# A decoder layer on one core: GpSimd takes the context split, the second norm and its high part

## The chip, the core and the metric

The kernel runs on one core of one Trainium2 chip. The metric is the device time of one execution in microseconds (us), as the median of repeated runs; lower is better. In the profile PE is TensorE (PEld its weight loads), DVE is VectorE, ACT is ScalarE, POOL is GpSimd, and SP the engine that issues most transfers. SPq and ACTq are rows in which an engine issues transfers.

## What is computed

One pre-norm decoder layer on x of shape (4, 256, 256), with a context of the same shape. Cut to what matters:

```python
x = x + self_attention(layernorm(x), w_qkv, w_o)       # 16 heads of 16, causal
x = x + cross_attention(layernorm(x), ctx, ctx)        # 8 heads; queries, keys, values as given, no weights
x = x + ffn(layernorm(x), w1, b1, w2, b2)

def bit_linear(x, w, b, dim_in):                       # ffn: bit_linear, gelu, bit_linear
    x_norm = x / sqrt(mean(x * x) + 1e-6) * dim_in ** -0.5
    scale = 127.0 / clip(max(abs(x_norm)), 1e-5)
    x_q = clip(round(x_norm * scale), -128, 127) / scale
    w_q = sign(w) * mean(abs(w))
    return einsum('bsd,od->bso', x_q, w_q) + b
```

## The kernel before

Everything stays in SBUF. The attention is cut into 16 units: units 0 to 7 are self attention (batch b = u // 2, head half c = u % 2, eight heads each), units 8 to 15 are cross attention (four heads each). Precision near float32 comes from splits: a self query or key is the sum of three bfloat16 parts (hi, mid, lo) that are stacked by transfers into 96 rows of `own_st`, so that one matmul forms all products. The cross queries `y2` and the context `ctx_raw` are split in two parts of type float32r (hi, lo), stacked in `early_st` and `late_st`; the queries go through a scratch tensor in HBM.

The engines run in program order, tied by semaphores. What stands where comes from one list of steps, which `plan` makes from the tables `PLACES` (a slot and a point for each kind of step), `LAST` (the order of the tail, slot 16) and `FILLS` (how many idle matmuls PE puts ahead of a step to stay busy). Each engine walks the list and takes from a step what is its own. A step `("head", u, i)` is: PE makes the transposed scores of head i of unit u (L1205) and the scores of head i of unit u + 1 (L1178, with the causal mask added at L1184); DVE reduces the latter to maxima (L948 self, L951 cross); ACT takes the exponential (L740); in self units POOL zeroes the future, two heads at a time (`causal`, L538). Maxima are split on POOL (`split_max`, L624), turned by PE into a row (L1143) and written by ACT (L750). `values` multiplies the probabilities with v (L1254); in a self unit its first step waits until all four masks of that unit are done.

Steps that this case speaks of:

- `restack` (L400): six transfers each for queries and keys of a batch; for batch 0 once per head half. Those of the first half count up `q_first` and `k_first`.
- `first_norm` and `norm1`: statistics of x (L874) and first norm (L892) on DVE. `norm1(b + 1)` stands inside step `("k", b)`.
- `norm2`: DVE normalises into y2 (L892, twice 128x256) and casts it to `y2_hi` (L1007); POOL subtracts for `y2_lo` (L655); SP stores both (step `store2`) and stacks them (step `q2`).
- `ctx_hi` on ACT (L821), `ctx_lo` on DVE (L1014): the two parts of the context.
- `turn1`, `up`, `gelu`, `peak`, `round`, `turn2`, `down`: the feed-forward of one half batch (b, c). `turn1` turns the codes and, through `alpha_inv`, three columns that carry 1/alpha; `up` (L1302, L1304, L1306) adds the bias by a product of `alpha_st` (3 rows) and `b1_st` (3 rows), float32r, in two matmuls of 256 columns (L1304) per 512 columns. `turn2` turns the rounded codes by ACT copies (L786), `down` multiplies by w2.
- `floor1`, `floor2`, `inverse_alpha`: scalars per row on POOL.

```python
rest, mid, lo = {"q": (q_rest, q_mid, q_lo), "k": (k_rest, k_mid, k_lo)}[name]
pool.tensor_copy(mid[:], rest[:]).then_inc(s[name + "_mid_ready"], 1)
pool.tensor_tensor(lo[:], rest[:], mid[:], ALU.subtract).then_inc(s[name + "_lo_ready"], 1)
```

Of the kernel before, what the change touches and what calls it, by code (L numbers as in the profile page):

```python
# [36 lines left out]
class Unit:  # L37
# [16 lines left out]
    "v_w": (-1, -2), "own v": (-1, -1), "self max 0": (-1, 5.95), "self max 1": (0, 1.65), "xt": (-3, -0.55),  # L54
    "q": (-3, 6.55), "k": (-2, -1.7), "v": (-2, 8.55), "first xt": (-1, 0.3), "first q": (0, -2),
    "first k": (0, 4.75), "first v": (-2, 8.7), "self value 0": (0, 1.5), "self value 1": (-6, 1.8),
    "self value 2": (4, 5.35), "self value 3": (2, 5.95), "cross value 0": (1, 5.25),
    "cross value 1": (-2, 1.65), "cross value 2": (6, 1.85), "cross value 3": (-7, 5.6),
    "self sums": (-2, -0.05), "cross sums": (3, 1.8), "cross max 0": (-1, 4.2), "cross max 1": (-1, 5.85),
    "den": (2, 1.45), "spread": (2, 3.65), "cross den": (2, -1.4), "cross spread": (2, 1.55), "proj": (3, 10),  # L60
    "norm2": (4, 5.15), "store2": (4, 4.95), "q2": (-3, 5.35), "ctx_hi": (-4, 6.25), "ctx_lo": (-3, 9.5),
    "ctx_t": (-1, -0.3), "k2": (-2, 4.55), "norm3": (3, -1.7), "codes": (3, -0.4), "alpha1": (3, -0.65),
    "turn1": (3, 5.25), "up": (3, 9.85), "gelu": (3, 9.55), "peak": (4, 4.8), "round": (4, 4.85),
# [1347 lines left out]
```

## Time and profile before

| | us |
|---|---|
| median of 3 runs | 209.31 |
| lowest, highest | 209.23, 211.04 |
| the profiled execution | 209.97 |
| its span, first to last instruction | 208.2 |

The profiled execution is 1.77 us longer than its span, and 0.66 us above the median. Self attention runs to about 110 us of the span, the cross units with the feed-forward among them to about 182 us, and the tail, the rest of the feed-forward, to the end.

### The profile page before, as it was taken

Reading aid. Unit: us, or ns where it says so; the run is one execution under the profiler, and the core shown is the slowest. Engines: PE = TensorE matmul, PEld = TensorE weight load, DVE = VectorE, ACT = ScalarE, POOL = GpSimd, SP = SyncE. Lnnn points to the kernel's source line nnn. Section 1 sums busy time; section 2 is a strip of 40 time slices with the busy share of each in tenths; the row PEclk is TensorE's granted clock in tenths of the full one; section 3 lists DMA queues with packets and bytes.
Section 4 is the critical chain, followed back from the end, with each engine's and each line's share of the span. In section 5 each row is a group of like instructions: output and inputs, shape, how many; then the busy total and the mean of one; then the engine's idle time right before and its main releaser. Section 6 shows DMA issues by size and latency. Waiting matters only on the chain.

```text
span 208.2 us, 4615 instructions
## 1 busy us (share of the span) xinstructions
PE 182.2 (88%) x1642; PEld 128.6 (62%) x1642; DVE 147.9 (71%) x362; ACT 152.7 (73%) x272; POOL 90.7 (44%) x199
## 2 busy tenths in 40 slices
PE   7597849789899999989799988998799989988974
PEld 5475528568687877777577766554555555454653
DVE  2449873644869698668839779968949883888571
ACT  6631265587589678888898847799997998748862
POOL 4621242613953487444631214625334343537570
PEclk9999996999999999999999999999999999999999
DMA  5962345561660174580573696510000000100002
GB/s 160 335 185 76 91 84 146 136 221 50 180 168 9 47 205 136 164 190 3 186 224 97 219 239 158 151 51 3 0 0 30 0 0 3 50 2 28 27 0 76
DMA packets 19894, 21.50 MB, mean 103 GB/s; under 512 B 2536, under 2 KB 15512, under 8 KB 19864
## 3 DMA queue, kind: packets, MB, share of 16 engines
q1 hardware_dynamic: 19440, 21.02, 35.5%
q8 instruction: 13, 0.21, 0.5%
q10 hardware_dynamic: 432, 0.20, 0.4%
q14 instruction: 9, 0.07, 0.1%
HBM read 8.52 MB, written 3.15 MB: 56 GB/s over the span
## 4 chain that ended last, share of the span: by engine, by line
PE 47%; DVE 24%; ACT 12%; issue 8%; DMA 2%; POOL 2%; ACTq 1%; SPq 1%; DVEq 0%
PE ps_g L1131 15%; PE ps_v L1254 8%; PE ps_t L1205 6%; PE ps_g L1121 6%; PE ps_s L1178 5%; DVE mx L951 4%; PE ps_s L1184 3%; DVE stats L874 3%; DMA xs<-in_x 2%; DVE mx L948 2%; ACT L740 2%; ACT L775 2%; PE ps_g L1143 2%; DVE sc L1042 2%; DVE y L892 2%
## 5 line engine op out<-in xcount | busy, mean ns | idle before, releaser
L740 ACT ACTIVATE probs<-ps_t 128x384 f32<-128x384 f32 (+1 forms) x96 | 46.4, 533 | 5.2 <-PE ps_t L1205 4.6
L948 DVE TENSOR_REDUCE mx<-ps_s 128x3 f32<-128x384 f32 x64 | 33.0, 551 | 9.8 <-PE ps_s L1184 9.6
L538 POOL TENSOR_SCALAR_AFFINE_SELECT probs<-probs 128x512 f32<-128x512 f32 x32 | 20.4, 643 | 11.4 <-ACT probs L740 11.2
L750 ACT ACTIVATE own_st<-ps_g 8x1024 bf16<-8x1024 f32 x16 | 16.2, 1011 | 11.7 <-PE ps_g L1143 11.6
L545 POOL TENSOR_TENSOR rstd<-var_e,root 128x2 f32<-128x2 f32 (+1 forms) x16 | 10.1, 631 | 33.6 <-DVE var_e L887 20.4
L1205 PE MATMUL ps_t<-own_st 104*128 104x256 bf16 (+1 forms) x128 | 21.5, 251 | 2.9 <-issue 2.9
L1178 PE MATMUL ps_s<-own_st 96*128 96x256 bf16 (+1 forms) x128 | 21.6, 250 | 2.2 <-DVE mx L948 2.0
L951 DVE TENSOR_REDUCE mx<-ps_s 128x2 fp32r<-128x512 f32 x32 | 20.7, 681 | 3.5 <-PE ps_s L1178 3.5
L1184 PE MATMUL ps_s<-mask,identb 128*128 128x256 bf16 x64 | 17.9, 280 | 0.0
L1131 PE MATMUL ps_g<-x_t,wqkv_t 128*128 128x256 f32 x64 | 15.5, 386 | 1.1 <-DVE x_t L914 1.1
L1254 PE MATMUL ps_v<-probs,v_one 128*32 128x256 f32 (+1 forms) x256 | 14.6, 334 | 2.0 <-POOL probs L538 2.0
L1205 PEld LDWEIGHTS ps_t<-own_st 104*128 104x128 bf16 x128 | 10.9, 100 | 7.5 <-issue 5.1
L1131 PEld LDWEIGHTS ps_g<-x_t,wqkv_t 128*128 128x128 f32 x64 | 11.9, 196 | 2.7 <-DVE x_t L914 1.3
L874 DVE BATCH_NORM_STATS2 stats<-xs 128x6 f32<-128x256 f32 x24 | 9.4, 422 | 5.4 <-DMA xs<-in_x 5.0
L1178 PEld LDWEIGHTS ps_s<-own_st 96*128 96x128 bf16 x128 | 9.5, 99 | 5.2 <-DVE mx L948 3.6
L624 POOL CAST mx_part<-mx 128x8 bf16<-128x8 f32 x16 | 4.3, 267 | 18.2 <-DVE mx L956 18.0
L1205 PE MATMUL ps_t<-late_st 97*128 97x256 f32 x32 | 7.8, 324 | 3.7 <-ACT w_attn L775 1.4
L786 ACT ACTIVATE h_t<-ps_g 128x512 bf16<-128x512 f32 x16 | 8.9, 602 | 2.1 <-PE ps_g L1121 1.8
L1254 PEld LDWEIGHTS ps_v<-probs,v_one 128*32 128x32 f32 x256 | 6.3, 108 | 6.3 <-POOL probs L538 2.5
L758 ACT ACTIVATE summed<-ps_v 128x512 f32<-128x512 f32 x16 | 9.5, 596 | 0.7 <-PE ps_v L1254 0.5
L1341 PE MATMUL ps_t<-ones 128*128 128x256 bf16 x50 | 8.8, 311 | 1.0 <-POOL ones L509 1.0
L1254 PE MATMUL ps_v<-probs,ones 128*32 128x256 f32 x128 | 9.4, 388 | 0.0
(150 smaller groups left out, 461.1 us busy)
## 6 DMA issues: line engine op xcount, KB each, us to landing
w_raw<-in_L_ffn_w SPq DMA_DIRECT2D x2, 1024.0 KB, 6.6
early_st<-scratch SPq DMA_DIRECT2D x6, 256.0 KB, 4.2
late_st<-scratch SPq DMA_DIRECT2D x6, 256.0 KB, 4.0
own_st<-q_hi SPq DMA_DIRECT2D x9, 128.0 KB, 2.4
own_st<-k_hi SPq DMA_DIRECT2D x9, 128.0 KB, 2.4
xs<-in_x SPq DMA_DIRECT2D x4, 256.0 KB, 5.1
ctx_raw<-in_ctx SPq DMA_DIRECT2D x8, 128.0 KB, 2.5
scratch<-y_hi SPq DMA_DIRECT2D x4, 256.0 KB, 2.7
```

The costliest lines, as they stand in the source:

```text
L538: pool.affine_select(out=p, in_=p, compare_op=ALU.is_ge, fill=0.0, base=0, pattern=[[0, 2], [0, C], [1, P]], channel_multiplier=-1).then_i ...
L740: act.activation(prob(un, i), src, ACT.Exp, scale=SCALE1 if un.kind == "self" else SCALE2).then_inc(s["exp_done"], 1)
L750: act.activation(row(un, j), maxima, ACT.Copy, scale=-1.0).then_inc(gen_free[k % 2], 1)
L874: return dve.bn_stats(stats[:, l, b, c, :], xs[:, b, c, :])
L948: dve.tensor_reduce(mx[:, un.u % 2, i, :], tile[:, P:512].rearrange("p (n k) -> p n k", n=3), AX.X, ALU.max).then_inc(s["s_free"], 1)
L951: dve.tensor_reduce(mx2[:, un.u % 2, i, :], tile.rearrange("p (m n) -> p m n", m=2), AX.X, ALU.max).then_inc(s["s_free"], 1)
L1121: last = pe.transpose(tile[0:rows, at:at + P], src, idn[:])
L1131: last = pe.matmul(tile[:, a:e], lhs, rhs, start=(j == 0), stop=(j == len(terms) - 1))
L1178: last = pe.matmul(tile[:, m * 256 + few:(m + 1) * 256], q[0:MAXROW, m * P:(m + 1) * P], k[0:MAXROW, 0:256 - few], start=(m == 1), stop=(u ...
L1184: last = pe.matmul(diagonal, identb[:], mask[:], start=False, stop=True, skip_group_check=True)
L1205: last = pe.matmul(tile[:, a + few:a + 256], k[0:rows, n * P:(n + 1) * P], q[0:rows, few:], start=True, stop=True)
L1254: last = pe.matmul(ps_v[32 * g:32 * g + 32, a:o + 256], lhs, rhs, start=(n == 0), stop=(n == 1))
```

## The change

1. POOL makes both parts of the context (`high_context`, `low_context`), which ACT and DVE made.
2. POOL makes the second norm and its high part (`y2`, `y2_hi`) beside the low part that it had.
3. The bias product of `up`: six bfloat16 rows in place of three float32r rows, one matmul of 512 columns in place of two of 256. `inverse_alpha` has two more small steps for it, `split_bias` three more, SP three more small transfers.
4. `floor1` and `floor2` are a square root (`pow` with 0.5) in place of a product with the inverse root; the factor 1e-5 is moved into scales.
5. The statistics of batches 2 and 3 and the first norm have steps of their own (`stats`, `y1`) in the list.
6. For batch 0, first half, the two transfers of the keys' mid part go out from ACT's queue.
7. In the last batch `round` runs in two halves of 512 columns, and `turn2` waits for its half; in all batches `down` waits for its first four turned blocks, then for the other four.
8. `PLACES`, `LAST` and `FILLS` have other numbers, and a table `MOVED` shifts single steps.

```diff
@@
+    "stats 2": (-1, -0.2), "stats 3": (-1, 3.4), "first y1": (-1, -1.4), "y1": (-4, 3.01), "v_w": (-1, -1),
...
+MOVED = {
+    ('sums', 1): (0, -0.3), ('sums', 10): (0, 2), ('gelu', 1, 1): (0, -0.6), ('turn2', 1, 0): (0, 0),
...
+        later, further = MOVED.get(step, (0, 0))
+        u, point = u + later, point + further
...
-                    restack(sp, b, "k", 0, ("mid", "lo"))
+                    restack(sp, b, "k", 0, ("lo",))
...
-                r = rstd[:, 2, b, c:c + 1]
-                pool.wait_ge(s["rstd_ready"], l_seq[(2, b, c)])
-                pool.tensor_scalar(v[:, 3], var_e[:, 2, b, c:c + 1], r, EPS_Q, ALU.mult,
-                                   ALU.mult).then_inc(s["floor1_ready"], 1)
+                n = l_seq[(2, b, c)]
+                pool.wait_ge(s["var_ready"], n)
+                pool.tensor_tensor(v[:, 3], var_e[:, 2, b, c:c + 1], half[:, 0:1], ALU.pow).then_inc(s["floor1_ready"], 1)
...
-                link(pool.tensor_copy(alpha_inv[:, c, 0:2], v[:, 0].to_broadcast([P, 2])))
-                pool.tensor_tensor(alpha_inv[:, c, 2:3], v[:, 0], alpha_inv[:, c, 0:1].bitcast(F32),
+                link(pool.tensor_copy(alpha_inv[:, c, 0:3], v[:, 0].to_broadcast([P, 3])))
+                link(pool.tensor_tensor(v[:, 0], v[:, 0], alpha_inv[:, c, 0:1], ALU.subtract))
+                link(pool.tensor_copy(alpha_inv[:, c, 3:5], v[:, 0].to_broadcast([P, 2])))
+                pool.tensor_tensor(alpha_inv[:, c, 5:6], v[:, 0], alpha_inv[:, c, 3:4],
                                    ALU.subtract).then_inc(s["alpha_inv_ready"], 1)
...
+            def high_context(b):
+
+                pool.wait_ge(s["ctx_in"][b], 32)
+                if b >= 2:
+                    pool.wait_ge(s["k2_in"][b - 2], 48)
+                pool.tensor_copy(ctx_hi[:, b % 2], ctx_raw[:, b % 2]).then_inc(s["ctx_hi_ready"], 1)
+
+            def low_context(b):
+
+                pool.wait_ge(s["ctx_hi_ready"], b + 1)
+                pool.tensor_tensor(ctx_lo[:, b % 2], ctx_raw[:, b % 2], ctx_hi[:, b % 2].bitcast(F32),
+                                   ALU.subtract).then_inc(s["ctx_lo_ready"], 1)
...
                     if name == "norm2":
+                        pool.wait_ge(s["rstd_ready"], l_seq[(1, b, 0)])
+                        if b >= 1:
+                            pool.wait_ge(s["y2_lo_ready"], b)
+                            pool.wait_ge(s["y2_out"][b - 1], 32)
+                        for c in range(C):
+                            last = pool.tensor_scalar(y2[:, c, :], xs[:, b, c, :], mv[:, 1, b, c, 0:1],
+                                                      rstd[:, 1, b, c:c + 1], ALU.subtract, ALU.mult)
+                        link(last)
+                        pool.tensor_copy(y2_hi[:], y2[:]).then_inc(s["y2_hi_ready"], 1)
                         pool.wait_ge(s["y2_hi_ready"], b + 1)
...
-                    if step[2] == 0:
-                        restack(act, b, "k", 0, ("hi",))
+                    restack(act, b, "k", 0, ("hi", "mid")[step[2]:step[2] + 1])
...
-                dve.tensor_scalar(hid_of(b, c), hid_of(b, c), sc[:, b, 12, c:c + 1], ROUND, ALU.mult,
-                                  ALU.add).then_inc(s["round2_done"], 1)
+                for a, e in halves(b):
+                    dve.tensor_scalar(hid_of(b, c)[:, a:e], hid_of(b, c)[:, a:e], sc[:, b, 12, c:c + 1], ROUND, ALU.mult,
+                                      ALU.add).then_inc(s["round2_done"], 1)
...
-                        for a in (0, 256):
-                            pe.matmul(tile[:, a:a + 256], alpha_st[:, c, :], b1_st[:, i * 512 + a:i * 512 + a + 256],
-                                      start=False, stop=False, skip_group_check=True)
+                        pe.matmul(tile, alpha_st[:, c, :], b1_st[:, of], start=False, stop=False)
...
-                    products(step, 0, [(0, D, [(h_t[:, c, j, :], w2_t[:, j, :]) for j in range(J)])])
+                    k, tile = gen(step)
+                    wait_gen_free(pe, k)
+                    for j in range(J):
+                        if j % 4 == 0:
+                            wait_gen_done(pe, ("turn2", b, c), j // 4)
+                        last = pe.matmul(tile[:, 0:D], h_t[:, c, j, :], w2_t[:, j, :], start=(j == 0), stop=(j == J - 1))
+                    last.then_inc(gen_full[k % 2], 1)
```

Where the order moves, in three places. The first is SP at the start, batch 0, first half: the parts of q and k go into `own_st`; before:

```order
L400 DMA own_st<-q_mid 16x8x256 [waits q_mid_ready]
L400 DMA own_st<-q_mid 16x8x256
L400 DMA own_st<-q_lo 16x8x256 [waits q_lo_ready]
L400 DMA own_st<-k_mid 16x8x256 [waits k_mid_ready]
L400 DMA own_st<-k_mid 16x8x256
L400 DMA own_st<-k_lo 16x8x256 [waits k_lo_ready]
L400 DMA own_st<-q_hi 16x8x256 [waits q_hi_ready,k_first]
```

and now on SP:

```order
L445 DMA own_st<-q_mid 16x8x256 [waits q_mid_ready]
L445 DMA own_st<-q_mid 16x8x256
L445 DMA own_st<-q_lo 16x8x256 [waits q_lo_ready]
L445 DMA own_st<-k_lo 16x8x256 [waits k_lo_ready]
L445 DMA own_st<-q_hi 16x8x256 [waits q_hi_ready,k_first]
```

and on ACT, behind the high parts of the second half (L794, L795) and ahead of the evacuation of the turned v weights (L779):

```order
L794 ACTIVATE q_hi<-ps_g 128x256 [waits gen_full0]
L795 ACTIVATE k_hi<-ps_g 128x256
L445 DMA own_st<-k_mid 16x8x256 [waits k_mid_ready]
L445 DMA own_st<-k_mid 16x8x256
L779 ACTIVATE wqkv_t<-ps_g 128x2x256 [waits gen_full1]
```

The two k_mid transfers have left SP's queue; k_lo, and with it the second half's stacks, stand two issues earlier.

The second place is DVE in unit 0, around the keys of batch 1 (`k_rest`) and the first norm of batch 2 (`y`); before:

```order
L948 TENSOR_REDUCE mx<-ps_s 128x3 [waits s_full]
L922 TENSOR_TENSOR k_rest<-ps_g,k_hi 128x512 [waits k_lo_ready,k_hi_ready,gen_full0]
L892 TENSOR_SCALAR y<-xs,mv,rstd 128x256 [waits rstd_ready,gen_free1]
L892 TENSOR_SCALAR y<-xs,mv,rstd 128x256
L948 TENSOR_REDUCE mx<-ps_s 128x3 [waits s_full] x3
L956 TENSOR_TENSOR mx<-mx 128x4 [waits s_free]
```

and now (L1013 is the maximum, L987 `k_rest`, L957 the norm, L1021 the join of maxima):

```order
L1013 TENSOR_REDUCE mx<-ps_s 128x3 [waits s_full] x3
L957 TENSOR_SCALAR y<-xs,mv,rstd 128x256 [waits rstd_ready,gen_free1]
L957 TENSOR_SCALAR y<-xs,mv,rstd 128x256
L1013 TENSOR_REDUCE mx<-ps_s 128x3 [waits s_full]
L1021 TENSOR_TENSOR mx<-mx 128x4 [waits s_free]
L987 TENSOR_TENSOR k_rest<-ps_g,k_hi 128x512 [waits k_lo_ready,k_hi_ready,gen_full0]
L1013 TENSOR_REDUCE mx<-ps_s 128x3 [waits s_full] x4
```

The norm no longer follows `k_rest` directly; one maximum and the join stand between them, and the norm comes first.

The third place is POOL in unit 4, from the last but one mask to the first of unit 5; before:

```order
L538 AFFINE_SELECT probs<-probs 128x2x256 [waits exp_done] x2
L655 TENSOR_TENSOR y_lo<-y,y_hi 128x512 [waits y2_hi_ready]
L624 CAST mx_part<-mx 128x4x2 [waits mx_ready]
L625 TENSOR_TENSOR mx_part<-mx,mx_part 128x4x2 [waits pool_step]
L538 AFFINE_SELECT probs<-probs 128x2x256 [waits exp_done]
L559 CAST b_part<-b_raw 128x8 [waits b1_in]
L561 TENSOR_TENSOR b_part<-b_raw,b_part 128x8 [waits b1_split]
L538 AFFINE_SELECT probs<-probs 128x2x256 [waits exp_done]
```

and now (L584 is the mask, L724 the norm, L727 the high and L729 the low part, L674 `ctx_hi`):

```order
L584 AFFINE_SELECT probs<-probs 128x2x256 [waits exp_done] x2
L724 TENSOR_SCALAR y<-xs,mv,rstd 128x256 [waits rstd_ready]
L724 TENSOR_SCALAR y<-xs,mv,rstd 128x256
L727 CAST y_hi<-y 128x512 [waits pool_step]
L729 TENSOR_TENSOR y_lo<-y,y_hi 128x512 [waits y2_hi_ready]
L687 CAST mx_part<-mx 128x4x2 [waits mx_ready]
L688 TENSOR_TENSOR mx_part<-mx,mx_part 128x4x2 [waits pool_step]
L584 AFFINE_SELECT probs<-probs 128x2x256 [waits exp_done]
L674 CAST ctx_hi<-ctx_raw 128x512 [waits ctx_in0]
L674 CAST ctx_hi<-ctx_raw 128x512 [waits ctx_in1]
```

Between the second and the last mask of unit 4 there were one big step and a pair of small ones; now there are three big steps more in that place (two halves of the norm and a cast), and two casts of the context follow the last mask.

## Rows read from the trace of the kernel before

**Rows 1.** The page's first part: busy time of each engine.

```profile
PE 182.2 (88%) x1642; PEld 128.6 (62%) x1642; DVE 147.9 (71%) x362; ACT 152.7 (73%) x272; POOL 90.7 (44%) x199
```

**Rows 2.** By stretch: length; busy PE, PEld, DVE, ACT, POOL; clock, DMA, GB/s.

```profile
20.00:40.00 20.00, 14.90 (x104) 11.06 (x103) 14.27 (x32) 10.45 (x18) 7.62 (x15) 0.91 0.41 103
...
140.00:160.00 20.00, 17.20 (x150) 10.88 (x142) 15.89 (x39) 18.49 (x33) 8.06 (x19) 1.00 0.03 9
...
74.00:83.00 9.00, 9.00 (x104) 6.91 (x106) 8.00 (x19) 7.97 (x17) 7.33 (x15) 1.00 0.57 160
```

**Rows 3.** Timeline of the start: the first head stacks, then PE.

```profile
12.59 1.99 ACTq L400 DMA_DIRECT2D own_st<-k_hi  x3
...
14.90 0.38 ACT L721 ACTIVATE k_hi<-ps_g 128x256 bf16<-128x256 f32 x1
...
16.25 1.24 SPq L400 DMA_DIRECT2D own_st<-k_mid  x2
...
17.54 0.60 SPq L400 DMA_DIRECT2D own_st<-k_lo  x1
...
19.59 1.83 SPq L400 DMA_DIRECT2D own_st<-q_hi  x3
...
29.71 0.33 PE L1205 MATMUL ps_t<-own_st 104*128 104x256 bf16 x2 [2.88 <-issue]
```

**Rows 4.** Timeline of PE, three waits in the self stage (in brackets).

```profile
39.09 0.34 PE L1178 MATMUL ps_s<-own_st 96*128 96x256 bf16 x2 [1.50 <-DVE mx L948]
...
55.13 0.64 PE L1254 MATMUL ps_v<-probs,v_one 128*32 128x256 f32 x8 [0.99 <-POOL probs L538]
...
101.73 0.64 PE L1254 MATMUL ps_v<-probs,v_one 128*32 128x256 f32 x8 [1.04 <-POOL probs L538]
```

**Rows 5.** The chain: VectorE's normalising steps on it (start, us, what).

```profile
37.54 1.02 DVE y L892 x2
...
97.16 1.12 DVE y L892 x2
...
98.31 0.43 DVE y_hi L1007
...
127.41 0.66 DVE y L892 x2
```

**Rows 6.** Timeline of POOL around the second norm's low part.

```profile
78.27 1.28 POOL L538 TENSOR_SCALAR_AFFINE_SELECT probs<-probs 128x512 f32<-128x512 f32 x2
...
80.23 1.26 POOL L655 TENSOR_TENSOR y_lo<-y,y_hi 128x512 fp32r<-128x512 f32 x1 [0.69 <-DVE y_hi L1007]
...
98.82 1.27 POOL L655 TENSOR_TENSOR y_lo<-y,y_hi 128x512 fp32r<-128x512 f32 x1 [0.69 <-DVE y_hi L1007]
```

**Rows 7.** Groups by form: out<-in, count | busy us, mean ns | idle before.

```profile
L1014 DVE TENSOR_TENSOR ctx_lo<-ctx_raw,ctx_hi 128x512 fp32r<-128x512 f32 x4 | 2.7, 682 | 0.0
...
L655 POOL TENSOR_TENSOR y_lo<-y,y_hi 128x512 fp32r<-128x512 f32 x4 | 5.5, 1378 | 6.2 <-DVE y_hi L1007 6.2
...
L608 POOL TENSOR_TENSOR xs<-xs,b_all 128x256 f32<-128x256 f32 x8 | 8.0, 1002 | 0.0
...
L615 POOL CAST k_mid<-k_rest 128x512 bf16<-128x512 f32 x3 | 2.0, 665 | 2.6 <-DVE k_rest L922 2.6
...
L571 POOL CAST alpha_inv<-sc 128x2 fp32r<-128x2 f32 x8 | 1.5, 186 | 0.5
```

**Rows 8.** The longest waits: ACT for the up products.

```profile
ACT L775 <- PE ps_t L1306: 3.4, 3, 1.9
```

**Rows 9.** The chain through the tail.

```profile
192.48 0.22 PE ps_t L1302
...
192.70 0.43 PE ps_t L1304 x2
...
200.56 0.61 ACT h_t L786
...
201.31 1.03 PE ps_g L1131 x8
```

More of the change, by code:

```diff
@@ L53 @@
 PLACES = {
[L54 to L63, printed above, removed]
[4 rows of a table removed]
-}
@@ new lines @@
+    "self value 3": (2, 5.95), "cross value 0": (2, 5.25), "cross value 1": (-2, 1.65),
+    "cross value 2": (7, 1.7), "cross value 3": (-7, 5.6), "self sums": (-1, -2), "cross sums": (3, 1.8),
+    "cross max 0": (-1, 3.75), "cross max 1": (-1, 6.85), "den": (2, 1.15), "spread": (2, 3.35),
+    "cross den": (2, -1), "cross spread": (2, 1.55), "proj": (3, 9.85), "norm2": (4, 5.55),
+    "store2": (4, 4.95), "q2": (-2, 5.9), "ctx_hi": (-4, 7.8), "ctx_lo": (-3, 10), "ctx_t": (-1, -2),
+    "k2": (-2, 4.85), "norm3": (3, -2), "codes": (3, -2), "alpha1": (3, 0), "turn1": (3, 5.25), "up": (3, 10),
@@ L136, in plan @@
             place(2 * b, "first v", "v", b)
+        if b >= 2:
+            place(0, f"stats {b}", "stats", b)
+        if b >= 1:
+            place(0 if b == 1 else 2 * b, "first y1" if b == 1 else "y1", "y1", b)
         if b >= 2:
@@ L194, in decoder @@
     t_of = {use: t for t, use in enumerate(t_use)}
-    l_seq = {(0, b, 0): b + 1 for b in range(B)}
+    l_seq = {(0, 0, 0): 1, (0, 1, 0): 2}
     for step in steps_in_order:
+        if step[0] == "stats":
+            l_seq[(0, step[1], 0)] = len(l_seq) + 1
         if step[0] == "proj":
@@ L368, in stack_tiles, with halves @@
             return tiles
+        def halves(b):
+            return ((0, INNER // 2), (INNER // 2, INNER)) if b == B - 1 else ((0, INNER),)
         def row(un, j):
@@ L511, in _ @@
             pool.memset(root[:], -0.5)
+            pool.memset(half[:], 0.5)
             pool.memset(minus_one[:], -1.0)
@@ L634, in _ @@
             pool.wait_ge(s["cross_ones_ready"], 1)
-            for b in range(2, B):
-                inverse_root(0, b)
             for u in sorted(slots):
@@ L1084, in _ @@
                     low(b, "k")
-                    if b + 1 < B:
-                        norm1(b + 1)
                 if name == "qk":
                     first_low(step[2])
-                if name == "qk" and step[2] == 1:
-                    norm1(1)
-                    for later in range(2, B):
-                        first_norm(later)
+                if name == "stats":
+                    first_norm(b)
+                if name == "y1":
+                    norm1(b)
                 if name == "proj":
                     proj(b)
-                if name == "norm2":
-                    norm2(b)
-                if name == "ctx_lo":
-                    split_context(b)
                 if name == "norm3":
```

138 lines of the change are left out of this document (78 added, 60 removed), and 13 rows, old and new, of tables (MOVED, PLACES).

## The prediction

> **What bounds the kernel now.** I read the busy shares first [rows 1]. PE is busy for 182.2 of 208.2 us and idle for 26.0; no other engine is over 73%. POOL, which takes on work here, is at 44%. The stretches [rows 2] then show that the share hides places: from 74 to 83 us PE is busy all 9.00 us, DVE 8.00, and POOL already 7.33, since self units 4 and 5 carry masks, maxima and the last key split on it. From 140 to 160 us ACT is busiest (18.49 of 20), PE has 17.20. From 20 to 40 us nothing is full (PE 14.90). So PE's own work bounds most of the self stage, ACT with PE the late cross units, and chains bound the start and the tail. The waits of PE [rows 4] and the chain [rows 5, 9] say what to price.
>
> **The start.** Transfers go out one after another. SP issues the two k_mid at 16.25 for 1.24 us and k_lo only at 17.54; the second half's stacks begin at 19.59, after all of k's first half has landed, and PE gets its data at 29.71, after 2.88 us of waiting [rows 3]. The change moves k_mid to ACT's queue, where one issue takes 1.99 / 3 = 0.66 us [rows 3]. ACT has its last high part done at 14.90 + 0.38 = 15.3 [rows 3], so k_mid is out at about 16.6, and SP's k_lo at 16.25 + 0.60 = 16.9. The later of the two lands about 1.0 us before today's k_lo (out at 18.1). SP then issues the same row of stacks from about 18.6, and PE starts 1.0 earlier: **-1.0**. Behind the two issues on ACT stands the copy of the turned v weights; it comes 1.3 us later. PE's v product waits for it, and the scores behind it wait today for the landing at 19.59; a product that ends by then costs nothing, so nothing is charged. The statistics of batch 3 also leave the place ahead of the first maxima, but SP, not DVE, ends this stretch, so: 0.
>
> **The stall at 37 us.** PE waits 1.50 us for a maximum [rows 4], because DVE runs `k_rest` and then both halves of the norm, 1.02 us [rows 5], while the ring of two score tiles is full. In the new order the norm stands ahead of the join and `k_rest`, so the two blocks are apart. Some 0.7 to 1.0 goes: **-0.8**. The 0.99 us at 55.13 [rows 4] is a mask behind the query split on POOL, 0.665 (the same cast) plus the subtraction; the step "q" now stands three heads earlier in the unit, away from the mask that PE waits for: **-0.8**.
>
> **POOL's new work.** One `norm2` was a subtraction; it becomes norm, norm, cast, subtraction. The trace shows no norm on POOL. Its ends: a one-input cast of 128x512 takes 0.665, so half of that, 0.33, below; a two-input operation on 128x256 takes 1.00 above [rows 7]. The norm reads one tile and two columns, which is nearer to the cast, but does two operations: I take 0.55. The block is 2 x 0.55 + 0.65 + 1.27 + two links of 0.1 = 3.2 us. Before, from the end of the masks (78.27 + 1.28 = 79.55) to the end of y_lo (81.49) passed 1.94, of which 0.69 was waiting for DVE [rows 6]. So the last mask of unit 4 and the split of the maxima ahead of it come 1.25 later (between 0.8 and 2.2). The first `values` of unit 5 waits for that mask, with at most a few tenths of slack. In unit 6 the same block ends at 98.82 + 1.27 = 100.09, after the same 1.94, and PE already waits 1.04 for the mask behind it [rows 4], so there is no slack; only the DVE work that slowed the small steps beside it goes. Together I charge **+1.4** for the two. The casts of the context behind the last mask (0.65 each) and `ctx_lo` (0.68 on DVE, 1.38 on POOL for the same form [rows 7]) fall between masks of later heads, or in cross units, where POOL has no masks: 0, with +1.4 kept for the range.
>
> The Trainium skill ("GPSIMD Engine Reference", Engine selection) speaks against this move: two-input work is about 2 times slower there, one-input work at about line rate. The trace agrees for the subtraction. By the rule the norm would cost what DVE pays, some 0.41 to 0.5, and the block 0.2 less than mine.
>
> **What DVE and ACT are rid of.** DVE loses four norms (0.66 to 1.12 a pair [rows 5]), four casts of 0.43 [rows 5] and four subtractions of 0.68 [rows 7]: 4 x (0.8 + 0.43 + 0.68) = 7.6 us of its 147.9. Where that was on the chain: 1.55 us at 97.16, which the POOL block above replaces, so nothing more; and 0.66 + 0.43 at 127.41, where masks are over and POOL's block has a whole unit and more before its stack is needed: **-1.0**. The steps in units 7 to 9 stood beside full PE: **-0.5**. ACT loses 4 casts, some 2.5 us, outside its full stretch: **-0.3**.
>
> **The bias product.** Two float32r matmuls take 0.43 of PE, one bfloat16 matmul of 512 columns 0.22 [rows 9]. There are 16 such pairs: 16 x 0.21 = 3.4 us of PE. Four pairs are in the tail, in the run of PE from 192.48: **-0.84**. Twelve are earlier, where ACT's exponentials and gelus fill the time, but ACT also waits 3.4 us for `up` [rows 8], and two pairs are on the chain: **-0.8** of 2.5. Against it, `inverse_alpha` has two more links of about 0.27 each (0.186 [rows 7] and the gap), and in the tail PE waits for it: **+0.55**. Elsewhere its result is ready microseconds ahead: 0. The three more bias transfers are small and lie units ahead of their use: 0.
>
> **The tail.** `down` runs 1.03 from 201.31, after the second ACT copy of 0.61 [rows 9]; now its first half runs during that copy: **-0.43**. The rounding in halves and the shorter `floor2` give 0.3 each to steps that then wait for PE: 0.
>
> **The sum.** -1.0 - 0.8 - 0.8 + 1.4 - 1.0 - 0.5 - 0.3 - 0.84 - 0.8 + 0.55 - 0.43 = -4.5. Against the profiled execution that is 209.97 - 4.5 = 205.5; that one was 0.66 above the median, so for the median 209.31 - 4.5 = **204.8**. The rest of the new order is not in the sum: with the same steps, shifted by a point or two, I see no sign for it, and give it 2 us both ways.
>
> **The rivals.** (a) **POOL becomes the bound of units 4 to 7.** With the dear end everywhere (norm 1.00, cast 0.67, subtraction 1.38), a block is 4.25, 2.3 over today's 1.94, twice 4.6 in place of my 1.4: the sum is -1.3. Then POOL and DVE must also hinder each other: the pair of norms takes 0.66 alone and 1.12 beside a mask [rows 5], 0.46 more. If 8 of the 20 moved operations cost a DVE step on the path that much, 3.7 more, the time is 209.3 + 2.4 = 211.7. It is slower than before from that block with three such hits. For it: POOL's 7.33 of 9.00 [rows 2]. Against: masks of the first heads have a whole unit of slack. The Trainium skill ("SBUF — State Buffer", two separate sides) calls this an exclusive lock on a port pair that the two share; the row of 1.12 fits it.
> (b) **Only the chains at both ends gain.** In the middle another engine takes over each time: -1.0 - 0.8 - 0.84 + 0.55 - 0.43 + 1.4 = -1.1, time 208.2, no change that can be told.
> (c) **The new order also removes waits that I left alone.** PE is idle for 26.0 us [rows 1]. PE's clock in the 20 to 40 stretch is 0.91 [rows 2], 1.8 us of full speed, after the wait of 2.88; if a shorter wait leaves it at its upper level (2.4 GHz), and another 2.5 of idle time goes, it is 204.8 - 4.3 = 200.5.
>
> **How the numbers follow.** Forecast 0.55, (a) 0.09, (b) 0.15, (c) 0.21. Range: 200.8 to 209.0, which takes in (b), most of (c) and the bounds of the POOL block, and leaves out (a). A change within 1% (2.1 us) can't be told from none. Faster by over 1%: 0.55 + 0.21 = 0.76; within: 0.15; slower: 0.09.
>
> **What would show it.** In the profile after: first k_lo issue near 16.3 and the second half's stacks near 18.6; PE's big wait ending near 28.7. A POOL block of four steps of about 3.2 us, and PE waiting 1 to 2 us for a mask after units 4 and 6. One bias matmul per 512 columns, PE's busy time down by over 3 us, DVE's by about 7.6, POOL's up by 15 to 20. I am wrong if the norm on POOL takes near 1 us or more, if DVE's maxima lengthen beside it, or if the middle orders differ more in waiting than in work.

## The result, and the profile after

The changed kernel takes 209.77 us (median of 20 runs, 206.62 to 212.04). The kernel before takes 210.16 beside it (20 runs, 208.98 to 212.12). The two medians differ by 0.4 us, or 0.2%, where 2.15% was forecast, and 209.77 lies outside the range of 200.8 to 209.0. The ratio of fast runs is 0.9881, 95% interval 0.9845 to 0.9917, a gain of some 1.2%; it leaves out the ten of the changed kernel's 20 runs that were over 1.5% above its fastest. The profiled run after is 206.82 us, its span 205.1.

One fact is needed to read every number below. Each run comes with TensorE's mean granted clock, and the time goes with it. Of the changed kernel's 20 runs, 7 had full clock (206.6 to 207.5, median 207.07) and 11 a mean below 0.99 (median 211.0). Its profiled run is one of the 7, so what follows from its profile holds for the best third of its runs. I therefore give medians of runs at full clock (0.998 and over) and at about 0.99 (0.99 to 0.992) beside the overall one. At full clock the kernel before spreads from 208.4 to 209.3 from one set of runs to the next, so a difference of a few tenths between two rows is not told from none by the times alone.

| kernel | median us | full clock | about 0.99 | runs below 0.99 |
|---|---|---|---|---|
| before (beside the experiments) | 210.4 | 208.7 (7) | 209.8 (34) | 38 of 79 |
| after | 209.8 | 207.1 (7) | 208.7 (2) | 11 of 20 |
| 1 norm back on VectorE | 204.3 | 204.2 (4) | 205.9 (2) | 0 of 6 |
| 2 context split back | 211.6 | none | 209.9 (4) | 8 of 12 |
| 3 k_mid back on SP | 213.1 | none | 210.3 (1) | 11 of 12 |
| 4 before, norm on POOL | 216.8 | none | none | 6 of 6 |
| 5 norm on VectorE, cast on POOL | 206.1 | 204.2 (2) | 206.3 (4) | 0 of 6 |
| 6 norm and context back | 207.0 | 205.5 (1) | 207.0 (5) | 0 of 6 |
| 7 before, bfloat16 bias | 211.6 | none | 210.5 (5) | 7 of 12 |
| 8 before, k_mid on ACT | 207.6 | 207.2 (6) | 208.0 (6) | 0 of 12 |
| 9 norm of batches 0 and 1 back | 206.2 | 205.2 (2) | 206.8 (4) | 0 of 6 |
| 10 as 1, fp32 bias | 206.4 | none | 206.4 (6) | 0 of 6 |
| 11 as 8, context split on POOL | 207.9 | 207.5 (4) | 208.4 (1) | 1 of 6 |
| 15 as 1, five stacks on ACT | 205.5 | 204.1 (1) | 205.5 (4) | 1 of 6 |
| 16 as 15, ctx_lo of batch 0 earlier | 204.0 | 204.0 (5) | 205.7 (1) | 0 of 6 |
| 17 as 16, maxima one head earlier | 203.5 | 203.5 (5) | 205.3 (1) | 0 of 6 |
| 18 as 16, maxima two heads earlier | 203.3 | 203.3 (4) | 205.1 (2) | 0 of 6 |

The page after, busy times, against [rows 1]; then two stretches of [rows 2] (length; busy PE, PEld, DVE, ACT, POOL; clock, DMA, GB/s):

```profile
PE 178.7 (87%) x1619; PEld 124.8 (61%) x1626; DVE 138.9 (68%) x348; ACT 151.3 (74%) x268; POOL 117.3 (57%) x238
```
```profile
20.00:40.00 20.00, 16.00 (x134) 12.48 (x132) 15.10 (x35) 12.84 (x21) 9.03 (x18) 1.00 0.55 141
140.00:160.00 20.00, 18.23 (x157) 10.96 (x158) 15.67 (x40) 19.65 (x33) 10.74 (x24) 1.00 0.03 9
```

POOL has 26.6 us more, DVE 9.0 less, PE 3.5 less; from 140 to 160 us ACT is now full. The start and the first stall in the timelines of the queues and of PE, against [rows 3, 4]:

```profile
14.91 0.56 ACTq L445 DMA_DIRECT2D own_st<-k_mid  x1
...
16.49 0.60 SPq L445 DMA_DIRECT2D own_st<-k_lo  x1
...
18.56 1.83 SPq L445 DMA_DIRECT2D own_st<-q_hi  x3
...
28.09 0.33 PE L1249 MATMUL ps_t<-own_st 104*128 104x256 bf16 x2 [1.69 <-issue]
...
34.45 0.34 PE L1222 MATMUL ps_s<-own_st 96*128 96x256 bf16 x2 [0.88 <-DVE mx L1013]
```

The second half's stacks go out 1.03 us earlier, PE starts 1.62 earlier, and the granted clock between 20 and 40 us is 1.00 in place of 0.91. The clock there differs from run to run, though: the profiles of experiments 2, 9 and 18, which have k_mid on ScalarE's queue too, show 0.91 in the same stretch. The stall at 37 is 0.88 in place of 1.50, the one at 55 is gone.

Then POOL's new block in units 4, 6, 8 and 9. The group of the norms by tile (minimum, median and maximum ns), and the timeline of POOL from 94 us with the two waits of PE beside it:

```profile
L724 POOL TENSOR_SCALAR y<-xs,mv,rstd x8: 1221/1229/1453, 74.8 to 126.5; 128x256 f32<-128x256 f32 x8
```
```profile
94.30 2.43 POOL L724 TENSOR_SCALAR y<-xs,mv,rstd 128x256 f32<-128x256 f32 x2
96.81 0.61 POOL L727 CAST y_hi<-y 128x512 fp32r<-128x512 f32 x1
97.50 1.27 POOL L729 TENSOR_TENSOR y_lo<-y,y_hi 128x512 fp32r<-128x512 f32 x1
98.71 0.22 POOL L687 CAST mx_part<-mx 128x8 bf16<-128x8 f32 x1
99.01 0.23 POOL L688 TENSOR_TENSOR mx_part<-mx,mx_part 128x8 bf16<-128x8 f32 x1
99.17 0.65 POOL L584 TENSOR_SCALAR_AFFINE_SELECT probs<-probs 128x512 f32<-128x512 f32 x1
...
96.57 0.33 PE L1249 MATMUL ps_t<-own_st 104*128 104x256 bf16 x2 [1.13 <-issue]
...
99.87 0.64 PE L1298 MATMUL ps_v<-probs,v_one 128*32 128x256 f32 x8 [1.76 <-POOL probs L584]
```

A norm takes 1.23 us, not 0.55, and the block 4.47 (94.30 to 98.77), not 3.2. PE's wait for the mask behind it grows from 1.04 [rows 4] to 1.76, and a wait of 1.13 that was not there comes 3 us ahead of it (experiments 16 to 18 show that this one is not POOL's). The last block stands ahead of `alpha1` and `alpha_inv`, for which PE's first turn waits:

```profile
125.22 2.78 POOL L724 TENSOR_SCALAR y<-xs,mv,rstd 128x256 f32<-128x256 f32 x2
128.07 0.61 POOL L727 CAST y_hi<-y 128x512 fp32r<-128x512 f32 x1
128.76 1.29 POOL L729 TENSOR_TENSOR y_lo<-y,y_hi 128x512 fp32r<-128x512 f32 x1
...
132.69 0.19 POOL L622 TENSOR_TENSOR alpha_inv<-sc,alpha_inv 128x1 bf16<-128x1 f32 x1
...
132.98 0.41 PE L1338 MATMUL ps_g<-ident,w_raw 128*128 128x128 f32 x2 [1.15 <-issue]
```

A good ruler for where time goes is one event that each unit has once: ScalarE's copy `summed<-ps_v`. Its starts (us) in units 0, 1, 3, 5, 6, 9, 10, 14, 15, and the span:

| | 0 | 1 | 3 | 5 | 6 | 9 | 10 | 14 | 15 | span |
|---|---|---|---|---|---|---|---|---|---|---|
| before | 51.5 | 60.9 | 81.3 | 99.3 | 108.1 | 127.3 | 134.6 | 175.9 | 183.3 | 208.2 |
| after | 47.5 | 54.2 | 76.1 | 94.4 | 105.7 | 124.9 | 134.9 | 174.1 | 180.1 | 205.1 |
| experiment 1 | 48.0 | 54.6 | 76.6 | 94.8 | 104.3 | 123.6 | 132.6 | 171.8 | 177.8 | 202.7 |
| experiment 9 | 49.3 | 56.0 | 77.9 | 96.2 | 105.7 | 124.9 | 134.9 | 174.2 | 180.2 | 205.1 |

After leads by 4.0 us at unit 0, by 6.8 at unit 1 and 5.0 at unit 5, then by 2.4 at unit 6, and at unit 10 it is 0.3 behind. The stretch from one unit to the next repeats to 0.03 us between traces wherever neither the kernel nor the clock differs there, so the ruler resolves what the medians can't: from unit 3 to 4, where POOL's first block stands, after takes 10.50 and experiment 1 10.49.

### The profile page after: what moved, and what is told of

Its sections match the earlier page's. It is cut to its first block, busy times and chain, and to the rows that moved or that the text cites. A ratio compares the mean times of both kernels' runs of the same rounds, so it can differ in the third digit from the quotient of the medians.

```text
span 205.1 us, 4609 instructions
## 1 busy us (share of the span) xinstructions
PE 178.7 (87%) x1619; PEld 124.8 (61%) x1626; DVE 138.9 (68%) x348; ACT 151.3 (74%) x268; POOL 117.3 (57%) x238
## 4 chain that ended last, share of the span: by engine, by line
PE 51%; ACT 20%; DVE 10%; issue 8%; POOL 5%; DMA 3%; ACTq 1%; SPq 1%; POOLq 0%; DVEq 0%
PE ps_g L1175 14%; PE ps_v L1298 10%; PE ps_t L1249 7%; PE ps_s L1222 6%; PE ps_g L1165 5%; ACT probs L814 3%; PE ps_s L1228 3%; DMA xs<-in_x 3%; ACT L814 3%; ACT L849 3%; ACT w_attn L849 2%; PE ps_g L1365 2%; PE ps_g L1187 2%; DVE mx L1013 2%; ACT late_st L824 1%
## 5 line engine op out<-in xcount | busy, mean ns | idle before, releaser
L1013 DVE TENSOR_REDUCE mx<-ps_s 128x3 f32<-128x384 f32 x64 | 33.1, 551 | 10.0 <-PE ps_s L1228 9.5
L584 POOL TENSOR_SCALAR_AFFINE_SELECT probs<-probs 128x512 f32<-128x512 f32 x32 | 20.3, 640 | 7.2 <-ACT probs L814 7.0
L1222 PE MATMUL ps_s<-own_st 96*128 96x256 bf16 (+1 forms) x128 | 21.1, 246 | 1.4 <-DVE mx L1013 1.3
L687 POOL CAST mx_part<-mx 128x8 bf16<-128x8 f32 x16 | 3.6, 225 | 13.0 <-DVE mx L1021 12.9
L635 POOL TENSOR_SCALAR sc<-sc,rstd,w_mean 128x1 f32<-128x1 f32 x8 | 2.8, 349 | 13.8 <-DVE sc L1071 13.6
L724 POOL TENSOR_SCALAR y<-xs,mv,rstd 128x256 f32<-128x256 f32 x8 | 10.1, 1269 | 0.1
```

The lines of the kernel that those rows point to most:

```text
L584: pool.affine_select(out=p, in_=p, compare_op=ALU.is_ge, fill=0.0, base=0, pattern=[[0, 2], [0, C], [1, P]], channel_multiplier=-1).then_i ...
L1013: dve.tensor_reduce(mx[:, un.u % 2, i, :], tile[:, P:512].rearrange("p (n k) -> p n k", n=3), AX.X, ALU.max).then_inc(s["s_free"], 1)
L1222: last = pe.matmul(tile[:, m * 256 + few:(m + 1) * 256], q[0:MAXROW, m * P:(m + 1) * P], k[0:MAXROW, 0:256 - few], start=(m == 1), stop=(u ...
```

## The experiments

Theory T1: the norm on GpSimd is the loss. Its rivals: T2, the context split on GpSimd and its stack; T3, the new order.

**Experiment 1** puts the norm and cast back:

```diff
-    for c in range(C):
-        last = pool.tensor_scalar(y2[:, c, :], xs[:, b, c, :], mv..., rstd..., ALU.subtract, ALU.mult)
-    link(last)
-    pool.tensor_copy(y2_hi[:], y2[:]).then_inc(s["y2_hi_ready"], 1)
+    norm2(b)    # on VectorE, as in the kernel before
```

> The changed kernel with norm and high part of the cross queries on VectorE again, where the kernel before had them; all else as changed. Theory T1 (the norm on GpSimd takes 1.25 us for each 128x256 and makes its block 4.4 to 4.8 us long, which delays masks, context parts and alpha_inv): 2 to 4 us faster than the changed kernel, 203 to 205 us where the changed kernel's profile says 206.8; PE's waits at 99.87 and ahead of 132.98 go. T2 (the context split on GpSimd and the stack of it hold the middle up): less than 1 us faster. T3 (the new order itself loses what the start gains): less than 1 us faster, or slower, since VectorE gets 1.3 us more on each of four blocks.

Measured: 204.34 (ratio to before 0.9715, 0.9664 to 0.9766), 5.4 us under the changed kernel at the median and 2.9 at full clock. The ruler gives the places: against after, experiment 1 starts 0.45 late, wins 1.84 between units 5 and 6 and 0.96 between 9 and 10. Both waits of PE for POOL's block are gone; the wait of 1.13 stays. POOL at the same place:

```profile
95.51 1.27 POOL L722 TENSOR_TENSOR y_lo<-y,y_hi 128x512 fp32r<-128x512 f32 x1 [0.69 <-DVE y_hi L1065]
96.86 0.22 POOL L687 CAST mx_part<-mx 128x8 bf16<-128x8 f32 x1
97.16 0.23 POOL L688 TENSOR_TENSOR mx_part<-mx,mx_part 128x8 bf16<-128x8 f32 x1
97.32 0.64 POOL L584 TENSOR_SCALAR_AFFINE_SELECT probs<-probs 128x512 f32<-128x512 f32 x1
```

The mask starts at 97.32, not 99.17, though this run began later. T1 holds; T3, which expected less than 1 us, does not.

**Experiment 2** moves only `high_context` and `low_context` back to ScalarE and VectorE:

```diff
-    if name == "ctx_hi": high_context(b)    # GpSimd
-    if name == "ctx_lo": low_context(b)     # GpSimd
+    high_context(b) in ScalarE's steps, split_context(b) in VectorE's
```

> The changed kernel with the context's high part on ScalarE and its low part on VectorE again; all else as changed. T1: within 1 us of the changed kernel, since these six operations sit behind the last mask of a unit. T2: 1.5 to 3 us faster; the wait of 1.13 us at 96.57 for the stack of the first context goes. T3: within 1 us.

Measured: 211.63; at a clock of about 0.99 209.9 against 208.7, so 1.2 slower. T2 falls: the split on GpSimd gains. The wait that T2 named stays 1.13. In its profile PE waits 2.18 for the mask in place of 1.76, and the granted clock falls to 0.50 right after it.

**Experiment 3**, the start:

```diff
-    restack(sp, b, "k", 0, ("lo",))
+    restack(sp, b, "k", 0, ("mid", "lo"))
```

> The changed kernel with the two transfers of the middle parts of the first keys issued by SyncE again, in place of ScalarE's queue. If the start's gain comes from this move: PE's wait before the second half ends 1.0 to 1.6 us later, at 29.1 to 29.7, the granted clock between 20 and 40 us may fall below 1.00 again, and the whole is 0.5 to 1.6 us slower than changed. If it comes from the order (statistics and v weights moved): within 0.4 us of changed.

Measured: 213.11; at about 0.99 1.7 slower (one run against two), at the median 3.3. The clock from 20 to 40 is 0.91 again, and 11 of 12 runs have a mean below 0.99. PE's wait in its timeline:

```profile
30.14 0.48 PE L1250 MATMUL ps_t<-own_st 104*128 104x256 bf16 x2 [3.71 <-issue]
```

**Experiment 4** is the reverse of the first: the lines with a minus there, added to the kernel before.

> The kernel before with norm and high part of the cross queries on GpSimd, nothing else changed. T1: slower than before by 1 to 4 us, 210 to 213 us: the block is 4.4 us long in place of 1.94 and stands ahead of masks that PE waits for already. T2 and T3: within 1 us of before, since the block isn't what costs.

Measured: 216.84, 1.0286 (1.0223 to 1.0348) of before, more than T1 expected. In the old order the pair of norms takes 2.93 at this place, and PE waits 3.49 for the mask behind the block. The ruler has three places where it loses against before: 2.15 from unit 3 to 4, where PE waits 1.61 for a mask, 3.66 from 5 to 6, with a fall of the clock behind the wait, and 0.91 from 9 to 10. So in the old order POOL's first block costs as well.

```profile
101.52 2.93 POOL L657 TENSOR_SCALAR y<-xs,mv,rstd 128x256 f32<-128x256 f32 x2
...
107.58 1.03 PE L1259 MATMUL ps_v<-probs,v_one 128*32 128x256 f32 x8 [3.49 <-POOL probs L538]
```

**Experiment 5** leaves the cast of `y_hi` on GpSimd and puts only the two norms back.

```diff
-    pool.tensor_scalar(y2 ...)  x2
+    normalise(1, b, y2)         # VectorE; the cast behind it stays on GpSimd
```

> The changed kernel with the norm of the cross queries on VectorE again, while its high part stays on GpSimd. By the theory that the two norm instructions (2.5 us a block) are the cost and the cast (0.61) is not: within 0.8 us of the kernel of experiment 1, 204 to 205 us. If any work added to the block costs alike, the cast gives 0.6 of 3.1 us of the block's growth: 1 to 1.5 us above experiment 1.

Measured: 206.10, over the 204 to 205 that was expected, since only two of its six runs had full clock; at full clock 204.2, as experiment 1, at about 0.99 0.4 more. By the ruler the cast costs nothing from unit 5 to 6 (9.54, as experiment 1) and 0.26 from 9 to 10 (9.30 against 9.04). The norms are the loss.

**Experiment 6** joins the edits of 1 and 2, so that only order, transfers, bias and the small changes 4 and 7 are left.

> The changed kernel with norm, high part and the context split all where they were before; what is left of the change is the order, the transfers at the start and the bias. If the context split on GpSimd is worth as much as experiment 2 showed (1 to 4 us): 206 to 208 us. If it helped there only because ScalarE and VectorE stood behind GpSimd's long block: within 1 us of experiment 1, 204 to 205.

Measured: 207.00; 1.4 over experiment 1 at full clock (one run), 1.1 at about 0.99. The context split gains that by itself. The ruler has the places: 0.59, 0.60 and 0.53 lost against experiment 1 from unit 3 to 4, 4 to 5 and 5 to 6, and 0.52 won back from 6 to 7. Two waits of PE stand in the first two that experiment 1 has not, for the two engines that have the split again:

```profile
78.58 0.62 PE L1183 MATMUL ps_g<-identb,w_sign 128*128 128x128 bf16 x8 [0.83 <-ACT v_one L793]
...
91.87 0.34 PE L1240 MATMUL ps_s<-own_st 96*128 96x256 bf16 x2 [0.64 <-DVE mx L1011]
```

**Experiment 7**, the kernel before with the bias part alone:

```diff
-    for a in (0, 256):
-        pe.matmul(tile[:, a:a + 256], alpha_st[:, c, :], b1_st[:, i * 512 + a:i * 512 + a + 256], ...)
+    pe.matmul(tile, alpha_st[:, c, :], b1_st[:, of], start=False, stop=False)    # six bf16 rows
```

> The kernel before with the bias in six bfloat16 rows alone. By the sum of the prediction: -0.84 - 0.8 + 0.55 = -1.1 us against before. If PE's 3.4 us all count: -2.5 or more. If ScalarE's pace and the links of alpha_inv eat it: within 0.5 us of before.

Measured: 211.63, 1.008 (1.0039 to 1.0121) of before: no gain, rather 0.8 lost at about 0.99. The ruler puts the loss into the tail, 25.94 from unit 15 to the end in place of 24.95; in the old tail PE now waits for the longer chain of `alpha_inv`:

```profile
191.98 0.41 PE L1299 MATMUL ps_g<-ident,w_raw 128*128 128x128 f32 x2 [1.33 <-POOL alpha_inv L577]
```

**Experiment 8**, the kernel before with experiment 3's line the other way round.

> The kernel before with the two transfers of the first keys' middle parts on ScalarE's queue, nothing else. By the sum: -1.0 us, PE's long wait ends at 28.7 in place of 29.71. If the shorter wait also leaves PE's granted clock at its upper level between 20 and 40 us: -2 to -3 us at the runs' median. If the order of the statistics and weights is needed too: within 0.4 us of before.

Measured: 207.61, 0.9914 (0.9873 to 0.9955). Against before beside it, it gains 1.35 us at full clock (207.18 against 208.53, three runs) and 2.7 at the median: no run of 12 has a mean below 0.99, against 10 of the 23 runs of before beside it. Two transfers on another queue are worth about as much as the whole change.

```profile
28.14 0.33 PE L1204 MATMUL ps_t<-own_st 104*128 104x256 bf16 x2 [1.20 <-issue]
```

**Experiment 9** splits experiment 1 by batch:

```diff
-    norm2 on GpSimd for b in 0, 1, 2, 3
+    norm2 on VectorE for b in 0, 1; on GpSimd for b in 2, 3
```

> The changed kernel with norm and high part on VectorE for the first two of the four batches (the blocks that stand ahead of the masks of self units 4 and 6) and on GpSimd for the other two. If the masks carry the cost: within 1 us of experiment 1, 204 to 205.5. If the last block, ahead of alpha1 and alpha_inv near 130 us, carries it: 206 to 208. From the landmarks of the traces (1.4 us lost between units 5 and 6, 1.0 between units 9 and 10 against experiment 1) I expect about half of each, 205 to 206.

Measured: 206.17, at full clock 1.1 over experiment 1. The ruler says why: this run starts 1.36 late (its clock is 0.91 from 20 to 40 us), is still 1.37 late at unit 9, and 2.35 at unit 10. So the last block costs 0.98, the third nothing, and the masks of unit 6, where this kernel takes 9.55 as experiment 1 does, the other 1.84.

**Experiment 10**: experiment 1 with the bias of the kernel before (experiment 7's lines the other way).

> The kernel of experiment 1 with the bias in three fp32 rows, as before. If the bf16 bias gains in the new order: 0.5 to 1.5 us slower than experiment 1, 205 to 206. If it costs there as it does in the old order (experiment 7): 0.5 to 1 us faster, 203.3 to 204.

Measured: 206.37, all six runs at about 0.99, 0.45 over the two runs of experiment 1 there, which is hardly clear of the spread. The ruler agrees with it: 0.12, 0.11 and 0.20 are lost from unit 9 to 10, 13 to 14 and 14 to 15, and 0.12 is won in the tail (24.78 against 24.90). So the bias gains 0.3 to 0.4 in the new order.

**Experiment 11** adds the context lines of experiment 2, the other way, to experiment 8.

> The kernel before with the k_mid transfers on ScalarE's queue and the context split on GpSimd; order, norms and bias as before. If these two moves are most of what the changed kernel gains: -1.5 us for the first and -1 to -1.4 for the second, 205.5 to 206.5, about 1 to 2 us from experiment 1. If the context split only pays in the new order: as experiment 8, 207 to 208.

Measured: 207.86, 0.3 over experiment 8 at full clock. Its expectation of a gain fell: in the old order, the context split on GpSimd gains nothing.

**Experiment 12** sizes the norm by its parts, one form a row; it leaves parts of the norm out, so only its durations count:

```diff
+    b even: c=0 (xs - column);  c=1 (xs - 0.25) * 2.0
+    b odd:  c=0 (xs - 0.25);    c=1 (xs - column) * column
```

> The changed kernel with other forms of the norm on GpSimd, to size it by its parts: in batches 0 and 2 the first half subtracts one per-partition column and leaves the multiplication out, the second uses two constants; in batches 1 and 3 the first half subtracts one constant, the second is the norm as it is. If each arithmetic step costs alike: 0.6 us with one, 1.25 with two, columns or not. If the columns cost: 1.25 with columns, 0.6 or less with constants. If any tensor_scalar on fp32 costs 1.2 there: all four alike.

```profile
L731 POOL TENSOR_SCALAR y<-xs,mv,rstd 128x256 f32<-128x256 f32 x2 | 2.5, 1232 | 0.0
L727 POOL TENSOR_SCALAR y<-xs 128x256 f32<-128x256 f32 x2 | 2.2, 1086 | 0.0
L725 POOL TENSOR_SCALAR y<-xs,mv 128x256 f32<-128x256 f32 x2 | 1.9, 934 | 0.1
L729 POOL TENSOR_SCALAR y<-xs 128x256 f32<-128x256 f32 x2 | 1.7, 853 | 0.0
```

One run, 207.91 us. None of the three ideas holds by itself: one arithmetic step costs 0.85, the second 0.23 more, and each column instead of a constant 0.07 to 0.08. The cast of 128x512, at 0.61, was no measure for any of them.

**Experiments 13 and 14** are the changed kernel again, profiled in one more run each.

> The changed kernel once more, for a profile of a run at a lower mean granted clock (its profiled run had 1.000, its median lies 2.9 us above it). If the wait of 1.76 us ahead of 99.87 is what lets the clock fall: in a run with a mean clock below 0.99 the slices between 100 and 110 us show a granted clock below 1.00, as in experiments 2 and 4. If it falls at the start: only slices between 28 and 36 us show it.

> As experiment 13, a second look at the changed kernel, since the state of the clock differs from run to run.

They took 213.49 and 208.26 us, at mean clocks of 0.968 and 0.991. The stretches after the stall (length, PE busy, granted clock, DMA) in experiment 14, and then in 13:

```profile
98.00:100.00 2.00, 0.21 (x5) 1.00 0.55 204
100.00:102.00 2.00, 2.00 (x24) 0.63 0.61 187
102.00:104.00 2.00, 2.00 (x14) 0.51 1.05 288
104.00:106.00 2.00, 2.00 (x29) 1.00 0.99 230
```
```profile
102.00:104.00 2.00, 0.39 (x4) 0.71 0.38 144
104.00:106.00 2.00, 1.82 (x19) 0.50 0.68 218
106.00:108.00 2.00, 2.00 (x11) 0.50 1.02 286
108.00:110.00 2.00, 2.00 (x25) 0.59 1.10 246
```

0.50 is the lower level, 1.2 GHz. The same wait of 1.8 us that left the clock alone in the profiled run is followed by a fall here. Experiment 14 is level with that run to 0.01 us from unit 2 to unit 5 (94.34), and is 1.34 later at unit 7 (112.69 against 111.35). Experiment 13 has it at the start too (its 30 to 36 us), and loses 2.0 more between units 5 and 6. Of the five profiles that have the wait of 1.13 and one of 1.76 or more behind it (the profiled run and experiments 2, 3, 13, 14), three show the fall there; of the nine with the norm ahead of unit 6's masks on VectorE (1, 5, 6, 9, 10, 15 to 18), none does.

**Experiment 15**, from experiment 1:

```diff
     restack(sp, b, "q", 1)
-    restack(sp, b, "k", 1)
+    restack(sp, b, "k", 1, ("lo",))
...
+    act.wait_ge(s["k_first"], 96)       # ScalarE, after the copy of v
+    restack(act, b, "k", 1, ("hi", "mid"))
```

> The kernel of experiment 1 (norm and high part on VectorE), and the five transfers of the high and middle parts of the first keys' second half issued from ScalarE's queue after the copy of v, in place of SyncE's. If the row of transfers on one queue is what PE waits 2.11 us for at 28.55: that wait goes, no dip of the clock at the start, 202.0 to 202.7 us. If the transfers themselves are slower side by side, or the sign of w_o, which then comes 3 us later, or own_st is late: within 0.5 us of experiment 1, 203.9 to 204.6.

Measured: 205.48, at full clock 204.1 (one run): no gain, where 202.0 to 202.7 was expected if the row on one queue was the limit. The wait of 2.11 goes, and a wait of 1.67 for `q_rest` takes its place.

**Experiment 16** adds one line to the table of moves, `('ctx_lo', 0): (0, -3)`.

> As experiment 15, and ctx_lo of the first context one place earlier on GpSimd, ahead of the rstd that waits for VectorE. If the wait of 1.13 us at 97.02 is for that low part's stack: it goes, and the time falls 0.5 to 1.1 us below experiment 15. If it is hidden by what comes next: same as experiment 15.

Measured: 203.98. `ctx_lo` starts at 87.96, its transfer at 89.27 (92.36 in experiment 1), and PE still waits 1.13. My reading of that wait was wrong. What stands right ahead of it is a copy of ScalarE:

```profile
95.05 1.01 ACT L817 ACTIVATE own_st<-ps_g 8x1024 bf16<-8x1024 f32 x1
...
96.27 0.33 PE L1255 MATMUL ps_t<-own_st 104*128 104x256 bf16 x2 [1.13 <-issue]
```

**Experiments 17 and 18** test that, with `('max', 7, 0): (0, 1.4)` changed to `(0, 0.7)` and `(0, 0)`.

> The kernel of experiment 16, and the join of the maxima of unit 7 one head earlier on PE, so that ScalarE copies the rows of maxima ahead of one exponential. The wait of 1.13 us at 96.27 stayed in experiment 16; if it is for that copy (ScalarE, 1.01 us from 95.05, right ahead of it), it shrinks to 0.6 or less and the time falls by about 0.5 us, to 203.2 to 203.6. If it is for something else: unchanged at 1.13, 203.8 to 204.2.

> As experiment 17, but two heads earlier. If the wait is for the copy: it goes, and 1.0 us is gained against experiment 16, unless the exponential behind the copy then makes PE's values product wait; 202.8 to 203.6. If it is for something else: 203.8 to 204.2.

Measured: 203.51 and 203.33 (0.9695 of before, 0.9644 to 0.9746), within both ranges. The wait falls to 0.79, not to the 0.6 that was expected, then it goes; the second step gains 0.7 us on experiment 16 at full clock, not 1.0, for a mask of POOL is next:

```profile
96.10 0.33 PE L1255 MATMUL ps_t<-own_st 104*128 104x256 bf16 x2 [0.79 <-issue]
```
```profile
99.31 0.64 PE L1304 MATMUL ps_v<-probs,v_one 128*32 128x256 f32 x8 [0.67 <-POOL probs L584]
```

So the wait is for ScalarE's copy of the maxima, which the new order of the change puts right ahead of the head that needs it (experiment 6, the order without norm and split, has the 1.13 too). Experiment 18 beats both kernels, by 3% the one before.

## Why the prediction was wrong

The forecast was 204.8 and the median is 209.77. Of these 5.0 us, 2.3 lie between the forecast and the runs at full clock (207.07), and 2.7 between those and the median.

At full clock the whole goes from 208.5 (the three such runs of before beside experiment 8) to 207.1, in four steps that the runs separate (experiment 6 with a single run at full clock; at about 0.99 its steps are -1.0 and -1.1): k_mid -1.35 (experiment 8), order, bias, floors and halves (4 and 7 of the change) -1.65 (8 to 6), context split -1.35 (6 to 1), norm and cast on POOL +2.9 (1 to after). Step by step of the prediction:

- **The start, -1.0.** Mechanism and times right (stacks at 18.56, forecast 18.6). Undersized: 1.35 at full clock, 2.7 at the median (experiment 8). The extra at the median goes with the clock: the move alone takes the runs with a mean below 0.99 from 38 of 79 to 0 of 12. That was rival (c), priced from the stretch at 0.91, and its clock part came true in part: the profiles of experiments 2, 9, 10, 13 and 18, which have the move, still show a clock of 0.66 or 0.67 between 30 and 35 us, as before does. That the shorter wait is what keeps the clock up was argued, not shown.
- **The stalls at 37 and 55, -0.8 each.** Right: 0.62 less and 0.99 less. No run takes these two moves by themselves; the rows show them gone.
- **POOL's new work, +1.4.** This step failed. I took 0.55 for a norm, "nearer to the cast", and it is 1.23, over my dear end of 1.00 and past my own sign of being wrong, "near 1 us or more". A cast has no arithmetic; the row of the two-input operation, 1.00 for 128x256, was the near one. The block is 4.47 in place of 3.2, and against norm and cast on VectorE it costs 2.9 at full clock: 1.84 at the masks of unit 6, 0.96 at unit 10, and nothing in unit 4, where I had charged half of the 1.4.
- **DVE off the chain at 127, -1.0.** Wrong in sign. I wrote that POOL's block "has a whole unit and more before its stack is needed", and looked at the stack alone. What waits is the work queued behind the block on POOL: `alpha1` and `alpha_inv`. In place of a gain of 1.0, 0.98 is lost there (experiment 9). With the step above, the block was summed at +0.4 and costs +2.9; these are some 2.5 of the 3 us by which the gain at full clock, 1.45, falls short of 4.5.
- **Context split, 0.** Undersized: it gains 1.1 to 1.35 in the new order (experiments 6 and 1), nothing in the old (11). What goes are two waits of PE in units 4 and 5, for ScalarE's `v_one` and for a maximum of VectorE; which instruction of the split delays which is not shown.
- **Bias, -1.64.** Oversized. The pair of matmuls took 0.43 a time; the single one takes 0.32 (starts 190.07 and 190.39 below), not 0.22. The 0.22 was the chain's step for the w_t matmul ahead of the pair, which in the timeline of before takes 0.31 from its start to the next as well. So 16 pairs give 1.8 of PE, and the net with the two links is -0.3 to -0.4 in the new order (forecast -1.1) and above zero in the old.

```profile
190.07 0.39 PE L1350 MATMUL ps_t<-b_st,alpha_st 6*128 6x512 bf16 x1
190.39 0.39 PE L1351 MATMUL ps_t<-w_t,y_t 128*128 128x512 bf16 x1
...
189.26 0.41 PE L1338 MATMUL ps_g<-ident,w_raw 128*128 128x128 f32 x2 [0.54 <-POOL alpha_inv L622]
```

- **inverse_alpha, +0.55.** The row above, 0.54.
- **The tail.** From unit 15 to the end 24.95 before and 24.96 after: the 0.72 that I summed there is not found at that place. Experiment 10 splits it: the bias costs 0.12 there, order, floors and halves save 0.17 (24.95 to 24.78), where 0.43 was forecast for `down`. Between units 14 and 15, 1.34 is won, 0.20 of it by the bias (experiment 10) and the rest by order and halves, which no run separates.

With the block off GpSimd the time is near the forecast: experiment 1 measures 204.3 against 204.8. That is partly luck: the start and the context were too small in the sum, the bias and the step at 127 too large.

The second half of the error is the clock. I reckoned from one profiled run to the median by a constant 0.66. The changed kernel's median is 2.7 over its own full-clock runs, experiment 1's is 0.2. After the two long waits of PE from 95 to 100 us the clock falls in some runs, at 1.3 us a time (experiment 14). With the norm ahead of unit 6's masks back on VectorE, in experiments 1, 5, 6, 9, 10 and 15 to 18, one run of 54 has a mean below 0.99, against 11 of 20. Rival (a), that POOL becomes the bound of units 4 to 7, was right in its place and wrong in the total, because the gains at the start are real.

What is open: why the clock falls after the same wait in one run and not in another. The Trainium skill ("TensorE: Matmul & The Clock Gate", Part 1) says of the start of a kernel that the number of matmuls at the lower clock differs from run to run, depending on the phase of the chip's activity monitor. The runs here differ in the middle of the kernel (13 and 14 against the profiled one), and show no cause.

## What to carry to other kernels

Price a moved operation by a row of the same kind on the new engine, and arithmetic never by a cast. Then list all that is queued behind it there, and ask who waits for those, not only who waits for its result. And a stall on TensorE can cost more at the median than its row says: here, behind waits of 1.13 and 1.8 us, the clock fell in a part of the runs, at 1.3 us a time. So compare the median with the best runs before you believe a profile.
